# A gated cross-attention block on one core: the feed-forward stage in two parts of four batches, with the last attention batch, the weight-size loads and two units of V in another order

## The edit

- Hidden units are of 400 tokens (four batches): 16 units for batches 0 to 3, then 16 for batches 4 to 7, in five PSUM banks in turn. In odd units the third tap goes over ScalarE and GpSimd as before, in even ones VectorE does it. The output projection of batch 7 and its tokens go between the first units.
- The largest value per token is found from absolute values of pairs of units (ScalarE) and pairwise maxima (VectorE), and not by reductions over four units. The first part's scales are made during the second part's hidden units. Rounding and the output matmuls are done per part, the scale read straight from PSUM.
- In the last attention batch, the low parts of `outputs` 0 to 3 are made on GpSimd, the first output projections come later in PE's order, and all eight pieces of the second weight are scaled and signed there (four before), with three buffers instead of two. The residual's input `x` is loaded ahead of the last two pieces of the first weight.
- The weight-size loads start after the keys' copies. `size_of` goes behind the copies of the Q units, the V units and the first two exponentials of batch 0, and their total is used six scores later.
- In every batch after the first, units 1 and 2 of V come one place up, ahead of the scores of heads 0 and 1, on PE and ScalarE.

```diff
--- before.py
+++ after.py
-        g_act, g_size, conv, g_abs, tok_scale = overlay(
-            0, ("g_act", [P, FT, NT]), ("g_size", [P, 2, NT]), ("conv", [P, 3, NT]), ("g_abs", [P, NT]), ("tok_scale", [P, NT]))
+        w2_q, w2_raw0, w2_raw1 = overlay(R_W - FT * D, ("w2_q", [P, FT, D], BF16), ("w2_raw0", [P, PART]), ("w2_raw1", [P, PART]))
+        w2_raw = (w2_raw0, w2_raw1, w2_raw2)
+        g_act, g_size, conv, g_abs, side = overlay(
+            0, ("g_act", [P, FT, NT]), ("g_size", [P, 2, 2, NH]), ("conv", [P, 6, NH]), ("g_abs", [P, 2, NH]), ("side", [P, 2, NH]))
...
@@ -384,20 +386,21 @@
 
             def load_w2(n):
 
-                sp.dma_start(w2_raw[:, n % 2], flat_w[1][:, PART * n : PART * (n + 1)]).then_inc(w2_in[n % 2], 16)
+                sp.dma_start(w2_raw[n % 3][:], flat_w[1][:, PART * n : PART * (n + 1)]).then_inc(w2_in[n % 3], 16)
 
             sp.wait_ge(k_ready, KU * B)
             load_w1(0)
             load_w1(1)
+            sp.wait_ge(st_ready, NST * (B - 1))
+            sp.dma_start(x1[:], x.rearrange("b s d -> s b d")).then_inc(x2_in, 16)
             sp.wait_ge(v_ready, KT * B)
             load_w1(2)
             load_w1(3)
-            sp.wait_ge(st_ready, NST * (B - 1))
-            sp.dma_start(x1[:], x.rearrange("b s d -> s b d")).then_inc(x2_in, 16)
-            load_w2(0)
-            load_w2(1)
-            for n in range(2, PARTS):
-                sp.wait_ge(w2_q_done, n - 1)
+            sp.wait_ge(e1_used, H * B)
+            for n in range(3):
+                load_w2(n)
+            for n in range(3, PARTS):
+                sp.wait_ge(w2_q_done, n - 2)
                 load_w2(n)
             for b in range(B):
...
                 add_out_bias(b)
+            outputs_low(3)
             for k in range(12):
                 pair(i, k)
-                if k in (3, 4, 7, 8):
-                    scale_w2((3, 4, 7, 8).index(k))
+                if k in (0, 2):
+                    scale_w1(2 + k // 2)
+                if k >= 4:
+                    scale_w2(k - 4)
             add_bias(B - 1)
-            for f in range(FT - 2):
...
@@ -730,7 +736,7 @@
                 value(0, kt)
             for h in range(H):
                 qk(0, h)
-                if h == 7:
+                if h == 11:
                     pe.wait_ge(w_tot_done, 1)
                     pe.matmul(bank(HEAD_BANK, c1=2), ones[:], w_tot[:], start=True, stop=True).then_inc(wt_ready, 1)
...
@@ -750,10 +756,10 @@
                 mlp(i, 2)
                 value(b, 0)
                 mlp(i, 3)
+                value(b, 1)
                 qk(b, 0)
-                value(b, 1)
+                value(b, 2)
                 qk(b, 1)
-                value(b, 2)
                 qk(b, 2)
                 pair(i, 0)
                 qk(b, 3)
...
-            def hidden(f, half):
-
-                if half == 0 and f >= 3:
-                    pe.wait_ge(c2_done, f - 2)
-                    pe.wait_ge(tap_done, f - 2)
+            def hidden(n):
+
+                half, f = divmod(n, FT)
+                if n >= 5:
+                    pe.wait_ge(c2_done, n - 4)
                 for c in range(C):
                     for t in (yt_lo, yt_hi):
-                        last = pe.matmul(by_batch(2 * (f % 3))[:, half * HB : (half + 1) * HB], w1_q[:, c, P * f : P * (f + 1)],
-                                         t[:, c, half * NT // 2 : (half + 1) * NT // 2], start=c == 0 and t is yt_lo,
+                        last = pe.matmul(bank(h_bank(n), c1=NH), w1_q[:, c, P * f : P * (f + 1)],
+                                         t[:, c, half * NH : (half + 1) * NH], start=c == 0 and t is yt_lo,
                                          stop=c == C - 1 and t is yt_hi)
-                if half:
-                    last.then_inc(h_ready, 1)
+                last.then_inc(h_ready, 1)
+
+            def transpose_tops(half, k):
+
+                pe.wait_ge(top_done, half + 1)
+                for b in range(HB):
+                    last = pe.transpose(bank(k, p1=SQ, c0=P * b, c1=P * (b + 1)), g_top[half][:, SQ * b : SQ * (b + 1)], ident[:])
+                last.then_inc(gt_ready, 1)
+
+            def spread_scales(half, k):
+
+                pe.wait_ge(diag_done, half + 1)
+                pe.matmul(bank(k, c1=NH), ones[0:SQ, :], diag[:, half * HB : (half + 1) * HB, :].rearrange("p b q -> p (b q)"),
+                          start=True, stop=True).then_inc(scale_ready, 1)
 
             pe.wait_ge(w1_q_done, 4)
-            pe.wait_ge(yt_lo_done, B - 1)
             pe.wait_ge(o_used, B - 1)
-            for f in range(3):
-                hidden(f, 0)
-            project_out(B - 1)
-            transpose_tokens(B - 1)
-            pe.wait_ge(yt_lo_done, B)
-            for f in range(FT):
-                if f >= 3:
-                    hidden(f, 0)
-                hidden(f, 1)
-
-            pe.wait_ge(g_abs_done, 5)
-            for b in range(B):
-                last = pe.transpose(bank(6 + b // 4, p1=SQ, c0=P * (b % 4), c1=P * (b % 4 + 1)), g_abs[:, SQ * b : SQ * (b + 1)], ident[:])
-            last.then_inc(gt_ready, 1)
-
-            pe.wait_ge(diag_done, 1)
-            for k in range(2):
-                last = pe.matmul(bank(2 + k, c1=NT // 2), ones[0:SQ, :],
-                                 diag[:, k * HB : (k + 1) * HB, :].rearrange("p b q -> p (b q)"), start=True, stop=True)
-            last.then_inc(scale_ready, 1)
+            pe.wait_ge(e2_ready, NST * B)
+            for n in range(2 * FT):
+                if n == 1:
+                    pe.wait_ge(yt_lo_done, B - 1)
+                if n == FT:
+                    pe.wait_ge(yt_lo_done, B)
+                hidden(n)
+                if n == 2:
+                    project_out(B - 1)
+                if n == 8:
+                    transpose_tokens(B - 1)
+                if n == 21:
+                    transpose_tops(0, HEAD_BANK)
+                if n == 24:
+                    spread_scales(0, 3)
 
             pe.wait_ge(w2_q_done, PARTS)
...
             LAST = 4
+            pe.wait_ge(c2_done, 29)
             for f in range(FT - LAST):
                 pe.wait_ge(g_q_done, f + 1)
-                for b in range(B):
+                for b in range(HB):
                     out_tile(f, b)
-            for b in range(B):
+                if f == 6:
+                    pe.wait_ge(c2_done, 30)
+                    transpose_tops(1, 6)
+                if f == 10:
+                    pe.wait_ge(c2_done, 31)
+                    spread_scales(1, 0)
+            for b in range(HB):
                 for f in range(FT - LAST, FT):
                     if b == 0:
                         pe.wait_ge(g_q_done, f + 1)
+                    last = out_tile(f, b)
+                last.then_inc(y_ready, 1)
+            pe.wait_ge(c2_done, 2 * FT)
+            for f in range(FT - LAST):
+                pe.wait_ge(g_q_done, FT + f + 1)
+                if f == 0:
+                    pe.wait_ge(out_done, 1)
+                for b in range(HB, B):
+                    out_tile(f, b)
+            for b in range(HB, B):
+                for f in range(FT - LAST, FT):
+                    if b == HB:
+                        pe.wait_ge(g_q_done, FT + f + 1)
                     last = out_tile(f, b)
                 last.then_inc(y_ready, 1)
 
...
                 key_high(0, u)
-                if u == 0:
-                    act.wait_ge(wk_split, 1)
-                    load_seen(0)
-                    load_seen(1)
-                elif u > 2:
-                    size_of(u - 3)
             act.wait_ge(bq_done, 1)
+            act.wait_ge(wk_split, 1)
...
-                    if half == 1 or b > 1:
-                        size_of(5 + b - 2 + 3 * half)
                 for m in range(G):
                     n = G * half + m
                     act.wait_ge(q_ready, n + 1)
                     nc.scalar.activation(heads_out[:, half * HB : (half + 1) * HB, m, :],
                                          bank(2 + n % 2, c1=NT // 2).rearrange("p (b q) -> p b q", b=HB), ACT.Identity,
                                          bias=bq_c[:, m : m + 1], scale=SCALE).then_inc(q_nat_done, 1)
-                    if half == 0 and m < 3:
-                        size_of(7 + m)
-                    if half == 1 and m < 2:
-                        size_of(14 + m)
+                    size_of(n)
             for kt in range(KT):
                 value_copy(0, kt)
+                size_of(2 * G + kt)
...
@@ -1055,10 +1081,10 @@
                 inverse_t(i)
                 value_copy(b, 0)
                 load_soft_q(i)
+                value_copy(b, 1)
                 exp1(b, 0)
-                value_copy(b, 1)
+                value_copy(b, 2)
                 exp1(b, 1)
-                value_copy(b, 2)
                 pair(i, 0)
                 exp1(b, 2)
                 exp1(b, 3)
...
+            sign_w2(0)
             pair(i, 6)
```

(227 more changed lines are left out.)

112 lines of the change are left out of this document (28 added, 84 removed).

## The program it belongs to

```python
def bit_linear(x, w):                # activations rounded per token, weights to -1, 0, 1 times their mean size
    xq = round(x * 127 / max|x|) clipped, divided by the same scale   # per token
    wq = round(w / mean|w|) clipped to -1..1, times mean|w|
    return einsum('bsd,hd->bsh', xq, wq)

def attention(q_in, ctx):            # B=8, sq=100, sk=722, D=512, 16 heads of 32
    Q, K, V = linear projections
    qk = einsum('bhqd,bhkd->bhqk', Q, K);  scores = qk / sqrt(32)
    probs = softmax(scores)
    feats = [mean(scores), mean over q of max(scores), mean over q of var(probs)]   # per batch and head
    log_t = clip(w3 @ gelu(w2 @ gelu(w1 @ feats)), log 0.1, log 10);  t = exp(log_t)
    attn = softmax(qk / (2 t));  return linear(attn @ V, Wo, bo)

def ffn(x):                          # hidden 2048
    h = bit_linear(x, w1)
    h = depthwise_conv1d(h, conv_w, conv_b)      # three taps along the tokens, per hidden channel
    h = silu(h)
    return bit_linear(h, w2)

x = x + tanh(g_xattn) * attention(layernorm(x), ctx_1024)
x = x + tanh(g_ffn) * ffn(layernorm(x))
```

## Where the time went without the edit

| what | before |
|---|---|
| median of 3 runs | 812.0 us (807.19 to 816.26) |
| the profiled execution's own time, and its span | 812.71 us, 810.9 us |
| busy: PE, PEld, DVE, ACT, POOL | 80%, 67%, 63%, 49%, 43% |
| mean granted TensorE clock | 0.891 of full |
| PE busy in 130 to 530 us | 367.8 of 400 us |
| PE busy in 0 to 100 us | 50.0 of 100 us |
| PE busy in 750 to 780 us | 8.5 of 30 us |
| granted clock in 760 to 780 us | 0.50 |

### One profiled run, no edit

How to read it: one execution, slowest core, us unless ns; L and a number is a source line. 1 busy time by engine, 2 the same in 40 slices (tenths; PEclk the granted TensorE clock), 3 DMA queues, 4 the chain that set the end, 5 groups by cost and what they waited for, 6 DMA issues and landing times.

```text
span 810.9 us, 12926 instructions
## 1 busy us (share of the span) xinstructions
PE 645.5 (80%) x4902; PEld 543.7 (67%) x4902; DVE 512.8 (63%) x1001; ACT 393.3 (49%) x684; POOL 346.1 (43%) x335
## 2 busy tenths in 40 slices
PE   0726876999799799899879899989855768788187
PEld 0726754898698698688769779869733557778044
DVE  7932349487377467657647738848647663356885
ACT  0245434465366356455546536637632663686200
POOL 9500081058158338426606905815654534354000
PEclk9967885999999999999999989999976876889579
DMA  9588621531621711522333162152550011010002
GB/s 244 189 295 221 175 103 37 208 112 33 213 85 39 234 56 57 183 89 83 104 142 111 36 210 103 41 192 84 219 150 31 4 50 53 5 48 0 0 1 82
DMA packets 51169, 87.57 MB, mean 108 GB/s; under 512 B 14943, under 2 KB 42719, under 8 KB 49059
## 3 DMA queue, kind: packets, MB, share of 16 engines
q1 hardware_dynamic: 43076, 73.02, 27.5%
q10 hardware_dynamic: 8030, 13.72, 5.3%
HBM read 41.35 MB, written 4.92 MB: 57 GB/s over the span
## 4 chain that ended last, share of the span: by engine, by line
PE 58%; DVE 16%; DMA 9%; ACT 7%; POOL 4%; issue 2%; SPq 2%; ACTq 1%; POOLq 0%; DVEq 0%
PE psum L562 32%; PE psum L663 9%; PE psum L648 6%; PE psum L680 5%; DMA k<-kl 5%; PE psum L890 4%; DMA w_seen<-in_f_w 2%; DMA x<-in_x 2%; SPq L332 2%; DVE tok_scale L1493 2%; POOL e_sum L445 2%; DVE e_stats L1231 1%; DVE neg_max L1225 1%; ACT conv L1185 1%; PE psum L856 1%
## 5 line engine op out<-in xcount | busy, mean ns | idle before, releaser
L1225 DVE TENSOR_REDUCE neg_max<-psum 100x1 f32<-100x722 f32 x128 | 113.9, 891 | 85.1 <-PE psum L648 84.9
L445 POOL TENSOR_TENSOR e_sum<-e_sum,e 128x400 f32<-128x400 f32 (+1 forms) x128 | 134.2, 1048 | 74.2 <-ACT e L994 67.9
L982 ACT ACTIVATE e<-psum,neg_max 100x722 f32<-100x722 f32 x128 | 110.2, 862 | 104.7 <-DVE neg_max L1225 97.9
L1231 DVE BATCH_NORM_STATS2 e_stats<-e 100x6 f32<-100x361 f32 x256 | 123.4, 524 | 4.8 <-ACT e L982 4.7
L445 POOL TENSOR_TENSOR e_sum<-e 128x400 f32<-128x400 f32 x32 | 33.8, 1056 | 191.9 <-ACT e L994 174.0
L562 PE MATMUL psum<-ctx_lo,wk_hi 128*128 128x360 f32 (+1 forms) x256 | 90.0, 352 | 24.3 <-POOL ctx_lo L422 24.3
L663 PEld LDWEIGHTS psum<-qs,k 128*128 128x128 f32 (+1 forms) x768 | 96.9, 191 | 8.2 <-ACT e L994 6.8
L994 ACT ACTIVATE e<-psum 128x400 f32<-128x400 f32 x192 | 87.0, 502 | 27.5 <-PE psum L663 24.7
L663 PE MATMUL psum<-qs,k 128*128 128x100 f32 (+1 forms) x768 | 94.8, 268 | 5.8 <-ACT e L994 5.8
L648 PE MATMUL psum<-k,q 128*100 128x362 f32 (+1 forms) x256 | 75.4, 378 | 30.2 <-DMA k<-kl 17.8
L562 PE MATMUL psum<-ctx_hi,wk_hi 128*128 128x360 f32 (+1 forms) x256 | 87.2, 341 | 0.0
(11 more groups left out here) (178 smaller groups left out, 1180.5 us busy)
## 6 DMA issues: line engine op xcount, KB each, us to landing
k<-kh SPq DMA_DIRECT2D x64, 181.0 KB, 3.5
ctx_raw<-in_ctx_t SPq DMA_DIRECT2D x8, 1444.0 KB, 7.8
k<-kh SPq DMA_DIRECT2D x64, 180.0 KB, 3.2
w_seen<-in_f_w ACTq DMA_DIRECT2D x16, 512.0 KB, 4.6
k<-kl SPq DMA_DIRECT2D x32, 181.0 KB, 4.8
k<-kl SPq DMA_DIRECT2D x32, 180.0 KB, 3.7
q<-q_parts SPq DMA_DIRECT2D x24, 200.0 KB, 2.9
qs<-q_soft_hl ACTq DMA_DIRECT2D x24, 200.0 KB, 2.8
```

What stands on the lines that cost most here:

```text
L445: pool.tensor_tensor(acc, e2[0:n, (v - 1) % NE, :] if kt == 1 else acc, e2[0:n, v % NE, :], ALU.add).then_inc(e2_added, 1)
L982: nc.scalar.activation(e1[:, h % 2, :], scores_of(h % 2), ACT.Exp, bias=neg_max[:, stat_col(h) : stat_col(h) + 1]).then_inc(e1_ready, 1)
L1225: dve.tensor_reduce(neg_max[:, s : s + 1], scores_of(h % 2), AX.X, ALU.max, negate=True).then_inc(max_done, 1)
L1231: last = dve.bn_stats(e_stats[:, h, n, :], e1[:, h % 2, HALF * n : HALF * (n + 1)])
```

## Expected

ScalarE was to bound the hidden units, then VectorE the rounding. From 812 us, 8 (start), 6 (V's order) and 28 (last stage) came off and 4 went back: 774, with 3 of small waits 777 us, range 762 to 795.

## Timing with the edit

The edit saved 5.0% of the run time.

| what | before | after |
|---|---|---|
| median | 810.4 us (4 runs, 807.2 to 816.3) | 772.3 us (4 runs, 765.2 to 774.0) |
| ratio, 95% interval | | 0.950 (0.945 to 0.956) |
| span of the profiled execution | 810.9 us | 768.1 us |
| mean granted TensorE clock | 0.891 | 0.915 |
| PE busy in the span | 645.5 us | 637.8 us |

The change makes the kernel 38 us faster. The profiled executions differ by 42.8 us. I cut both spans at the same events of TensorE (the starts of the first score matmul, of the first feature matmul of the small MLP, and of the last score's last matmul; first hidden matmul; first output matmul; end).

The account below looks back on a forecast made before the run.

Parts of the forecast that it names:

- V's order: Steady batches: a V unit ahead of the first scores fills part of TensorE's 17.8 us wait for stacked keys; 6 us off.
- a start without the last batch: Last stage: in parts of four batches the hidden work starts without the last batch; no size of its own within 28 us.
- the end of the long maxima: Last stage: VectorE's long maxima vanish and ScalarE then bounds the hidden work; no size of its own within 28 us.
- The last stage: First hidden matmul to the end: hidden work ends near 736, the kernel near 783 instead of 811, 28 us less.
- the length of the hidden work: Last stage: 52 us for 16 pairs of units on ScalarE, with 4 for the last batch's normalisation and tables.
- The last batch's normalisation and the tables: Hidden work of the last stage: 4 us added to the 52 us of 16 pairs of units.
- ScalarE as the bound of the hidden units: Last stage: per pair two centres 1.0 us together, tap 0.5, Silu 0.87, absolute value 0.87; 3.2 us.
- VectorE as the bound of the rounding: After the hidden work: 32 half roundings near 28 us, 11 for maxima, second scales and first outputs, 8 after the last rounding.
- danger of a low clock under sparse matmuls: Slower case: fixed overhead and TensorE's lower clock cancel the last stage's gain, about 822 us; slower by over 1% had 0.02.
- The start: Before the projections: weight-size loads leave the chain ahead of token copies and go beneath the projections; 8 us off.
- The step that was wrong in sign: Last attention batch: more weight scaling and signs there give back about 4 us.

## Afterwards

### Why the prediction was right, and which of its terms were not

The prediction said 777 us, 35 us below before, in a range of 762 to 795 us; the kernel took 772 us, 38 us below. The main cause was forecast: the feed-forward stage in two parts. It is the largest piece, 18.4 of the 42.8 us between the two profiled executions. With V's order and the weight-size loads put back, so that this stage and the last batch's order act alone, the kernel took 788.1 us against 812.2, a gain of 24 us. The stretch from the last hidden matmul's start to the first output matmul's (749.7 to 776.57 before, 719.6 to 724.65 after) fell from 26.9 to 5.1 us, since the first part's maxima, scales and their transposes lie under the second part's hidden matmuls. With the stage in two parts but the maxima found by long reductions as before, this stretch is 8.7 us, so 18 of the 22 us are due to the two-part form. The output matmuls pay 9 us of it back. The prediction named two reasons for this stage, a start without the last batch and the end of the long maxima, and let the rounding follow the hidden work at once; that the first part's scales hide under the second part is only implied in its sum. The first reason hardly counts: the kernel before, too, began with three half units ahead of the last batch. The cut of the tokens was not tried apart from the rest of the stage's new form (five banks, the third tap's new place, the scale read from PSUM), so its share alone is open.

**The last stage, forecast 28 us shorter, got 18.4 (131.6 to 113.2 us).** The step that failed is the length of the hidden work, forecast as 57 us (52 at ScalarE's pace, 4 for the last batch) and measured as 68.6 from the first hidden matmul to the first rounding. The pace itself was right: 3.14 us per pair of units, forecast 3.2, which makes 50.2 us for 16. Two errors nearly cancel in it: the two half-size centres take 1.14 us and not 1.0, while Silu and the absolute value take 0.77 and 0.76 us and not 0.87 each. What was mis-sized is all that does not run at this pace, 18.4 us and not 4. The last batch's normalisation and the tables, which the 4 us stood for, took 5.2; the other 13 us had no term. By the timeline: 3.8 us until ScalarE takes the first unit (TensorE fills one, and ScalarE still rounds attention outputs and signs weights); 4.1 us in which TensorE does the last batch's output projection between two units; three table loads of 1.28 us, because the square root of the last batch's layer norm stands between two Silus; 1.4 us of the last batch's own work; 4.5 us where TensorE, in order, waits 4.4 us for the first part's maxima before it transposes them, and ScalarE behind it 2.75, 0.39 and 1.31 us. That makes 17.6 of the 18.4 us. Placing the transposes three units later only moved that wait to the next step (4.5 us for the scales), and the stage took 67.8 us.

The Trainium skill ("ScalarE: Activation LUTs", section "What ACT_TABLE_LOAD costs") gives about 1283 ns for a table load, plus about 1380 ns of drain for a switch. This trace agrees on the first, 1283 ns in each of three loads. It has no room for the drain at the switch at 666.84 us: the operation before it ends at 666.82, the load runs from 666.84 to 668.12, and Silu starts at 668.13, so the measured 1.3 us per switch decides here.

**ScalarE as the bound of the hidden units was right, but only just.** Without its absolute values the stage took 64.7 us and not 68.6, and a pair of units 2.93 us: TensorE, busy in 18.00 of 18.00 us of its steady part, took over. The absolute values cost 12 us of ScalarE's time (16 of 0.76 us) and taking them away gave 3.9. An engine's own sum says what it takes, not what taking it away gives.

**That the long maxima vanish was right, and is worth 7 us.** With the maxima again found by reductions over four units, of 3.06 us each, and all else in two parts, the kernel took 779.3 us, 7.0 more. ScalarE had 12 us of absolute values less to do in that kernel and it was slower: a long operation in VectorE's order stops the neighbours' sums that Silu needs.

**VectorE as the bound of the rounding was right**, forecast 47 us from the first rounding to the end, measured 44.6. A half rounding takes 0.88 us in sequence, forecast 0.86, and the output matmuls stretch from 29.9 us to 39.3 behind it. The granted clock was 0.94 in that stretch, so the forecast's danger of a low clock under sparse matmuls did not come.

**The start was forecast 8 us shorter and is 9.7 us shorter** at the first feature matmul (143.9 to 134.2 us). The first score came 13 us earlier, and 3.3 us went back, as ScalarE still sums weights among the first exponentials. With the loads alone put back this matmul started at 143.5 us again, though the kernel took only 5.2 us more by the medians; between two kernels that both have V's old order the loads made 7.5 us. How much reaches a typical end is open between 5 and 9 us.

**V's order was forecast at 6 us.** The steady batches became 11.1 us shorter in the two traces, but with V's order alone put back they lost 6.8 us of it and the kernel 8.3 us. A kernel with the old start and V's old order had 435.7 us there, not 440.1, so 4.4 us are not V's; they look like scatter, as five kernels with the same steady batches differed by 3.3 us there, but that is not shown. The mechanism was as forecast: the scores' wait for stacked keys fell from 17.8 to 3.7 us, and their wait for the exponentials' buffer rose from 4.6 to 9.5 us.

**The step that was wrong in sign is the last attention batch, forecast 4 us longer and 3.6 us shorter** (95.3 to 91.7 us). Six other kernels with its new order took 91.0 to 94.1 us there, so the gain is 1 to 4 us and the sign holds. The four further pieces of weight cost nothing that shows in the sum of this stretch's changes: from the end of the temperature step (last write of the split Q, 618.5 and 593.7 us) to the first hidden matmul it took 60.8 us before and 61.2 after. The gain lies ahead of it. Before, the chain of waits held this:

```profile
588.35 15.04 DMA x<-in_x
...
604.82 0.76 DVE x L1390
...
609.99 0.13 DVE log_t L1263
```

The load of the residual's input stood behind two 1 MB loads of the first weight and landed after 15 us. VectorE has the first two residuals and the low parts of two outputs in its order ahead of the temperature, so it waited for this load and began the temperature at 609.99, although TensorE's last product for it began at 603.86. After the change VectorE does the residuals behind the temperature, GpSimd does these low parts, and VectorE waits for TensorE alone:

```profile
585.63 0.23 DVE L1317 TENSOR_SCALAR log_t<-psum,tb_c 128x16 f32<-128x16 f32 x1 [10.24 <-PE psum L633]
```

Counted from the last score the temperature began 26.0 us later before and 22.4 us later after. TensorE's last product for it began 19.9 us after the last score before and 22.0 after, so the new order lost 2 us there and won about 6 behind it. The load itself is issued 4.4 us after the last score in both kernels, only with less in front of it. Which part of the reordering brought the gain is read from the chain; none was tried alone.

So the forecast total came near for a reason that has luck in it: the last stage gave 10 us less than forecast, and the last batch, V's order and the start together gave more, in the profiled pair with 4.4 us on top that the change does not explain.

### What to carry to other kernels

A stage with a global step in its middle (a maximum over all hidden units, then a rounding by it) can be cut into two halves, which hides the first half's global step under the second half's matmuls; 22 us of a 27 us gap between matmuls went away here, and 9 came back because the rounding became the bound. When such a stage is priced, the pace of its busiest engine is the easy part: list also every foreign piece in the order of the in-order engines (a projection between units, a table switch, a transpose that waits for a maximum), as these were 18 of 69 us. And look for the second-busiest engine before you price what relieving the first gives.

### What was not expected of the hardware

The durations of ScalarE's records overstate its pace: the centre shows 716 ns on average for 400 elements, but in the steady part the next operation starts 0.57 us after it, and the absolute value of 800 elements shows 904 ns and costs 0.76 us. Halving an operation on VectorE did not halve it: scaling 800 elements took 988 ns, 400 elements 565 ns (with the scale read from PSUM in place of SBUF); rounding 572 and 369 ns. And two executions of the same 3186 matmuls of the steady batches differed by 3.2 us of TensorE's busy time, with granted clocks of 0.97 and 0.98.
